# Second layer norm's moments inside expert attention: from VectorE's bn_stats to eight accumulating ScalarE passes per group

## The chip, the cores and the metric

The kernel runs on one core of a Trainium2 chip, in one launch. The metric is device time in microseconds (us) of that core; three runs of the kernel were timed and their median is given, and one further execution was taken with a profile. The engines of the core are TensorE (PE for its matmuls, PEld for its weight loads), VectorE (DVE), ScalarE (ACT), GpSimd (POOL) and SyncE (SP, which issues most DMAs). They run their own instruction streams and wait for one another on semaphores.

## The reference, cut to what matters

The input x is 32 batches of 128 tokens of 256 floats. Four layers follow one another, each behind a layer norm without weights:

```
x = x + cross_attention(layernorm(x), ctx, ctx)
x = x + expert_attention(layernorm(x))          # 8 heads, 8 value experts and 8 output experts a head, top 2 gated
x = x + cross_attention(layernorm(x) as queries, ctx, ctx, mask)
x = x + expert_ffn(layernorm(x))

def layernorm(x):
    m = mean(x, axis=-1); v = var(x, axis=-1)
    return (x - m) / sqrt(v + 1e-5)
```

In the expert attention each head computes q, k and scores, eight value projections of 128 columns which are weighted by a gate and summed to one, softmax(q k) v, and then eight output projections of 256 columns which are weighted by a second gate and added to x. When all eight heads have been added, the next layer needs mean and variance of each token's 256 values of x. These are the moments that the change is about.

## The kernel before, in words

A token lies in a partition, so x is one resident tile `X` of 128 partitions x 32 batches x 256. The expert attention walks heads (SH = 8) and, in each, groups of four batches (NG = 8, GB = 4): 64 bodies, numbered n. The weights of the next head are loaded, split into a high and a low part, and moved into place while a head runs (`split_high` on ScalarE at L860, `split_low` on GpSimd at L897).

Each engine has its own `body`, an instruction stream written out by hand; what orders them across engines is counting semaphores.

- TensorE: q and k (L1035), eight value units of 512 columns (`values`, L1046), with scores, transposes and `mix` (L1055, L1060, L1066) put between them, and then sixteen output units of 512 columns (`outputs`, L1074). The 24 value and output units of a body go round six PSUM banks (`psE`, NK = 6), so a unit waits in `e_ready` until the unit six before it has been read. The first four output units (numbers 8 to 11) come ahead of `mix(3)`, the last product of the small kind, which makes the tile C3; units 12 and 13 follow it, then 14 and 15, and so on to 23.
- VectorE: weighted sums of the value units (L971, L974), then four `bn_stats` (`measure`, L949) over the X of the group before, the softmax's reciprocal (L979), the gate times it (`gn`, L983), and then 24 weighted additions of output units to X (L995).
- ScalarE: copies and exponentials of the small tiles in the order of the list MISC, whose last entry is C3 (L879, L880), then `split_high` (L860), then the scaled copies of the four output units of the last pair of experts (L888: units 14, 15, 22, 23), two a unit.
- GpSimd: sum of the two halves of the values (L902), low parts (L907, L897), and the addition of the scaled copies to X (L911, L917, which counts `x_added`).

Body n of VectorE measures the group before it, so that GpSimd's additions to X have had time; the last group is measured behind the loops, and `merge_moments` (L1764 to L1777) turns the 6 numbers a token that `bn_stats` leaves into mean and variance in `mv`. The measurement is made in every head, and the last head's is what the next layer uses. Ahead of its additions to X VectorE waits for its own `measured`:

```python
dve.wait_ge(measured, (n + 1) * GB)
dve.wait_ge(x_added, (n + 1) * GB)
```

Of the kernel before, what the change touches and what calls it, by code (L numbers as in the profile page):

```python
# [7 lines left out]
ALU = mybir.AluOpType  # L8
ACT = mybir.ActivationFunctionType
# [19 lines left out]
def row(x, b):  # L29

    return x[:, bass.ds(b, 1), :].rearrange("p o d -> p (o d)")
# [702 lines left out]
        ins.then_inc(self.chained, 1)  # L734


def expert_attention(nc, X, mv, moments, gap, gate, const, rsc, xs, raw, W0, hw_dram, xs_dram, keep):

# [18 lines left out]
    with ExitStack() as ctx:  # L759
# [3 lines left out]
        def sem(name):  # L763
            return keep.enter_context(nc.semaphore(n + name))
# [35 lines left out]
        paired, taken = sem("paired"), sem("taken")  # L800
        x_added = sem("x_added")
        v_done, cc_done, cl_done = sem("v_done"), sem("cc_done"), sem("cl_done")
        measured, merged = sem("measured"), sem("merged")
        block = ctx.enter_context(nc.Block())

        def groups(eng, body):
# [43 lines left out]
        @block.scalar  # L850
        def _(act):
            act.sem_inc(m_free, 2)
            act.sem_inc(wh_done, NG)
            act.sem_inc(scaled, 2 * GB)

            def split_high(k, u):

                act.wait_ge(stage_in[u], (k - NG - u) * 8 + 16)
                act.wait_ge(moved[u], (k - u) * 16)
                nc.scalar.activation(split[u][0][:], stage[u][:], ACT.Copy).then_inc(wh_done, 1)  # L860

            def m_out(n, name):
                return psM[:, at[name] % 2, 0:T]

            def body(n, h, g, s, u):
                for m, name in enumerate(MISC):
                    b = int(name[1]) if len(name) == 2 else None
                    act.wait_ge(m_done, n * NM + m + 1)
                    if name == "q":
                        ins = nc.scalar.activation(qT, psM[:, m % 2, :], ACT.Copy, scale=SSCALE)  # L870
                    elif name == "k":
                        ins = nc.scalar.activation(kT, psM[:, m % 2, :], ACT.Copy)
                    elif name[0] == "S":
                        act.wait_ge(nm_done, n * GB + b + 1)
                        ins = nc.scalar.activation(pr[b][:], m_out(n, name), ACT.Exp, bias=nm[:, b:b + 1], accum_out=rs[:, b:b + 1])  # L875
                    elif name[0] == "T":
                        ins = nc.scalar.activation(pT[b][:], m_out(n, name), ACT.Copy)
                    else:
                        nc.scalar.activation(cc[b][:], m_out(n, name), ACT.Copy).then_inc(cc_done, 1)  # L879
                        ins = nc.scalar.activation(cs[b][0][:], m_out(n, name), ACT.Copy)  # L880
                    ins.then_inc(m_free, 1)
                split_high(n + NG, u)
                act.wait_ge(gn_done, n + 1)
                for b in range(GB):
                    act.wait_ge(e_done, n * NU + out_unit[b, LAST] + 1)
                    act.wait_ge(x_added, (n + NG - 1) * GB + b + 1)
                    for e in range(2):
                        nc.scalar.activation(sc[b][e], psE[:, out_unit[b, LAST] % NK, e * D:(e + 1) * D], ACT.Copy,  # L888
                                             scale=gn[:, b, 2 * LAST + e:2 * LAST + e + 1]).then_inc(scaled, 1)

            groups(act, body)

        @block.gpsimd
        def _(pool):
# [38 lines left out]
        @block.vector  # L933
        def _(dve):
            dve.sem_inc(added, OPS)
            scores_at = {0: 0, 1: 1, 4: 2, 5: 3}

            def links(h, after, s, unit, g):

                if unit in (2, 4, 6):  # L940
                    k = 3 * g + (unit - 2) // 2
                    if k < LINKS:
                        gates.link(dve, k, after, 1 - s, (h + 1) * LINKS)

            def measure(n, g):

                dve.wait_ge(x_added, (n + NG) * GB)
                for b in range(g * GB, (g + 1) * GB):
                    nc.vector.bn_stats(row(moments.rearrange("p b h k -> p b (h k)"), b), row(X, b)).then_inc(measured, 1)  # L949

            def body(n, h, after, g, s):
                dve.wait_ge(gates.chained, (h + 1) * LINKS)
                op = (n + 1) * OPS

                def scores_max(b):
                    dve.wait_ge(m_done, n * NM + at[f"S{b}"] + 1)
                    nc.vector.tensor_reduce(nm[:, b:b + 1], psM[:, at[f"S{b}"] % 2, 0:T], AX_X, ALU.max, negate=True).then_inc(nm_done, 1)  # L957

                for b in range(GB):
                    for j in range(2):  # L960
                        unit = 2 * b + j
                        if unit in scores_at:
                            scores_max(scores_at[unit])
                        links(h, after, s, unit, g)
                        dve.wait_ge(e_done, n * NU + unit + 1)
                        for e in range(SE // 2):
                            src = psE[:, unit % NK, e * SP:(e + 1) * SP]
                            w = gates.of(s, g * GB + b, 0)[:, j * (SE // 2) + e:j * (SE // 2) + e + 1]
                            acc = va[b][e % 2]
                            if j == 0 and e < 2:  # L970
                                ins = nc.vector.tensor_scalar(acc, src, w, None, ALU.mult)  # L971
                            else:
                                dve.wait_ge(added, op - 1)
                                ins = nc.vector.scalar_tensor_tensor(out=acc, in0=src, scalar=w, in1=acc, op0=ALU.mult, op1=ALU.add)  # L974
                            ins.then_inc(added, 1)
                            op = op + 1
                measure(n, (g - 1) % NG)
                dve.wait_ge(m_free, n * NM + at["S3"] + 3)
                nc.vector.reciprocal(rr[:], rs[:]).then_inc(rr_done, 1)  # L979
                dve.wait_ge(rr_done, n + 1)  # L980
                dve.wait_ge(scaled, (n + 1) * 2 * GB)
                go = gates.G[s][:, g * GB * 2:(g + 1) * GB * 2, :].rearrange("p (b k) e -> p b k e", k=2)[:, :, 1, :]
                nc.vector.tensor_tensor(gn[:], go, rr[:][:, :, None].to_broadcast([P, GB, SE]), ALU.mult).then_inc(gn_done, 1)  # L983
                dve.wait_ge(gn_done, n + 1)
                dve.wait_ge(measured, (n + 1) * GB)
                dve.wait_ge(x_added, (n + 1) * GB)
                for b0 in (0, 2):
                    for j in range(LAST):
                        dve.wait_ge(e_done, n * NU + out_unit[b0 + 1, j] + 1)
                        for e in range(2):  # L990
                            for b in (b0, b0 + 1):
                                src = psE[:, out_unit[b, j] % NK, e * D:(e + 1) * D]
                                xb = row(X, g * GB + b)
                                dve.wait_ge(added, op - 1)
                                nc.vector.scalar_tensor_tensor(out=xb, in0=src, scalar=gn[:, b, 2 * j + e:2 * j + e + 1], in1=xb,  # L995
                                                               op0=ALU.mult, op1=ALU.add).then_inc(added, 1)
                                op = op + 1

            for k in range(LINKS):
                gates.link(dve, k, 0, 0, 0)  # L1000
            with dve.Fori(0, SH // 2) as hh:
                for s in range(2):
                    h = hh * 2 + s
                    after = dve.snap((h + 1) % SH)
                    for g in range(NG):
                        body(h * NG + g, h, after, g, s)
            measure(SH * NG, NG - 1)
            dve.wait_ge(measured, (SH * NG + 1) * GB)
            merge_moments(nc, dve, moments, gap, mv, merged)

        @block.tensor
        def _(pe):
# [810 lines left out]
def build(nc, io, out):  # L1823
    with ExitStack() as keep:
        def sb(name, shape, dt=F32):
            return keep.enter_context(nc.sbuf_tensor(name, shape, dt))
# [68 lines left out]
        with ExitStack() as ctx:  # L1895
# [3 lines left out]
            W0 = [ctx.enter_context(nc.sbuf_tensor(f"W0{l}", [P, HW], F32R)) for l in range(2)]  # L1899
            with Signals(nc) as signals:  # L1900
                expert_inputs(nc, X, mv, rstd, const, selw, gate, xs_dram, xs, raw, W0, io["hw"], signals)
                expert_attention(nc, X, mv, moments, gap, gate, const, rsc, xs, raw, W0, io["hw"], xs_dram, signals)

        with ExitStack() as ctx:
            def local(name, shape):
# [63 lines left out]
```

## Time and profile before

| what | value |
|---|---|
| median of 3 runs | 3192.42 us (3187.24 to 3195.83) |
| the profiled execution's own time | 3192.55 us |
| span from its first to its last instruction | 3190.7 us |
| mean granted TensorE clock | 0.963 of full speed |
| TensorE busy with matmuls | 2962.4 us, 93% of the span |
| VectorE busy | 2333.1 us, 73% |
| ScalarE busy | 1474.0 us, 46% |
| GpSimd busy | 1459.6 us, 46% |
| expert attention, first to last matmul | 402 to 2209 us |

The profiled execution's own time is 1.85 us above its span, and 0.13 us above the median of the timed runs. Times in the rows below are us from the start of the span. "Busy" counts instructions under way; the ends of matmuls are modelled. The clock column is the TensorE clock that was granted, as a share of full speed: 1.00 is 2.4 GHz, 0.50 is 1.2 GHz.

### The profile page before, as it was taken

The page shows a single profiled execution, that of the slowest core. Times are in us where ns is not written, and L with a number is a line of the kernel's source. Part 1 is how long each engine was busy: PE and PEld are TensorE (multiplying, and loading weights), DVE is VectorE, ACT ScalarE, POOL GpSimd, SP SyncE. Part 2 cuts the span into 40 slices and gives each one's busy share as a digit, 9 for nine tenths or more (in the row PEclk, how much of TensorE's full clock was granted, in tenths as well). Part 3 has the DMA queues.
Part 4 walks back from the last instruction along what each step waited for, and adds up shares of the span by engine and source line. Part 5 has one row for each costly group of instructions (what it writes and reads, how often), then busy time and mean ns, then how long its engine had stood idle before and what let it go on. Part 6 is the DMA issues. An engine that isn't in the chain of part 4 may idle for free. (4 is left out here: it accounts for less than half of the span.)

```text
span 3190.7 us, 68587 instructions
## 1 busy us (share of the span) xinstructions
PE 2962.4 (93%) x18532; PEld 2461.2 (77%) x18532; DVE 2333.1 (73%) x6535; ACT 1474.0 (46%) x5220; POOL 1459.6 (46%) x1832
## 2 busy tenths in 40 slices
PE   5999799999999999999999999997999967999995
PEld 4777777777777777777777777776777755999995
DVE  5888487787777787777787777786899946555562
ACT  4888423333333333333333333332788812666663
POOL 3666534443344433344433343434455502666774
PEclk9999599999999999999999999998999958999998
DMA  2000412211222211211211122222000032333333
GB/s 88 15 15 12 162 53 73 73 66 57 73 73 73 73 69 53 73 73 73 73 72 53 69 73 73 73 73 79 14 13 13 10 106 62 84 79 80 85 66 79
DMA packets 111658, 205.59 MB, mean 64 GB/s; under 512 B 10369, under 2 KB 41346, under 8 KB 110850
## 3 DMA queue, kind: packets, MB, share of 16 engines
q1 hardware_dynamic: 91266, 175.97, 15.7%
q0 software_dynamic: 15360, 20.98, 4.0%
q10 hardware_dynamic: 4864, 6.82, 0.7%
q8 instruction: 54, 0.88, 0.1%
q14 instruction: 114, 0.93, 0.1%
HBM read 138.72 MB, written 31.46 MB: 53 GB/s over the span
## 5 line engine op out<-in xcount | busy, mean ns | idle before, releaser
L995 DVE SCALAR_TENSOR_TENSOR X<-ea_psE,ea_gn,X 128x256 f32<-128x256 f32 x1536 | 613.9, 476 | 40.8 <-PE ea_psE L1074 40.8
L974 DVE SCALAR_TENSOR_TENSOR raw<-ea_psE,ea_G,raw 128x128 f32<-128x128 f32 x1536 | 440.3, 342 | 27.0 <-PE ea_psE L1046 23.5
L902 POOL TENSOR_TENSOR raw<-raw 128x128 f32<-128x128 f32 x256 | 145.8, 570 | 672.3 <-DVE raw L974 672.3
L1046 PE MATMUL ea_psE<-W,xs 128*128 128x512 f32 x1536 | 409.0, 406 | 0.0
L1074 PE MATMUL ea_psE<-ea_W,ea_cs 128*128 128x512 f32 x1536 | 399.0, 406 | 9.5 <-DVE X L995 9.4
L1074 PE MATMUL ea_psE<-W,ea_cs 128*128 128x512 f32 x1536 | 399.0, 407 | 9.5 <-DVE X L995 8.9
L1046 PE MATMUL ea_psE<-ea_W,xs 128*128 128x512 f32 x1536 | 407.7, 405 | 0.0
L266 ACT ACTIVATE x_pr<-x_psS,x_nm 128x128 f32<-128x128 f32 x1024 | 367.5, 411 | 59.7 <-DVE x_nm L389 59.6
L313 POOL TENSOR_TENSOR x_pr<-x_pr,x_rr 128x512 f32<-128x512 f32 x256 | 270.3, 1066 | 251.2 <-DVE x_rr L393 251.0
L888 ACT ACTIVATE raw<-ea_psE,ea_gn 128x256 f32<-128x256 f32 x512 | 200.6, 475 | 389.8 <-PE ea_psE L1074 389.8
L1074 PEld LDWEIGHTS ea_psE<-W,ea_cs 128*128 128x128 f32 x1536 | 273.6, 188 | 100.3 <-DVE X L995 45.3
L1074 PEld LDWEIGHTS ea_psE<-ea_W,ea_cs 128*128 128x128 f32 x1536 | 273.6, 188 | 100.4 <-DVE X L995 45.3
L1046 PEld LDWEIGHTS ea_psE<-W,xs 128*128 128x128 f32 x1536 | 272.9, 189 | 50.0
L1046 PEld LDWEIGHTS ea_psE<-ea_W,xs 128*128 128x128 f32 x1536 | 272.1, 189 | 49.8
L957 DVE TENSOR_REDUCE ea_nm<-ea_psM 128x1 f32<-128x128 f32 x256 | 74.0, 289 | 306.1 <-PE ea_psM L1055 305.8
L911 POOL TENSOR_TENSOR raw<-raw 128x256 f32<-128x256 f32 x256 | 189.0, 738 | 203.2 <-ACT raw L888 203.2
L266 ACT ACTIVATION_READ_ACCUMULATOR x_pr<-x_psS,x_nm 128x1 f32 x1024 | 257.9, 252 | 0.0
L875 ACT ACTIVATE ea_pr<-ea_psM,ea_nm 128x128 f32<-128x128 f32 x256 | 94.1, 367 | 341.1 <-DVE ea_nm L957 341.1
L1666 DVE TENSOR_TENSOR ff_hs<-ff_hw,ff_hs 128x512 fp32r<-128x512 f32 x80 | 110.5, 1392 | 185.0 <-ACT ff_hs L1581 185.0
L1527 PE MATMUL ff_psH<-ff_xs,ff_W 128*128 128x256 f32 x1920 | 230.8, 280 | 4.4 <-issue 3.5
L917 POOL TENSOR_TENSOR X<-X,raw 128x256 f32 x256 | 189.1, 739 | 99.0 <-POOL raw L911 53.7
L1542 PE MATMUL ff_psY<-ff_W,ff_hs 128*128 128x256 f32 x1920 | 233.7, 280 | 0.0
(189 smaller groups left out, 5646.5 us busy)
## 6 DMA issues: line engine op xcount, KB each, us to landing
xs<-xs_dram SPq DMA_DIRECT2D x66, 1024.0 KB, 5.8
ea_stage<-in_hw SPq DMA_DIRECT2D x64, 288.0 KB, 5.7
ea_W<-ea_split SPq DMA_DIRECT2D x64, 288.0 KB, 2.6
W<-ea_split SPq DMA_DIRECT2D x64, 288.0 KB, 2.6
ff_stage<-in_fw SPq DMA_DIRECT2D x32, 512.0 KB, 4.2
x_cT<-in_ctxT SPq DMA_DIRECT2D x64, 128.0 KB, 2.0
xs_dram<-ei_xs SPq DMA_DIRECT2D x32, 256.0 KB, 2.0
X<-in_x SPq DMA_DIRECT2D x4, 1024.0 KB, 11.6
```

The costliest lines, as they stand in the source:

```text
L266: ins = nc.scalar.activation(pr[u][:, q, j, :], src[:, q, j, :], ACT.Exp, bias=nm[u][:, q, j:j + 1], accum_out=rs[u][:, q, j:j + 1])
L313: nc.gpsimd.tensor_tensor(pr[u][:, q], pr[u][:, q], rr[u][:, q, :, None].to_broadcast([P, HQ, T]), ALU.mult).then_inc(pn_ready[q], 1)
L888: nc.scalar.activation(sc[b][e], psE[:, out_unit[b, LAST] % NK, e * D:(e + 1) * D], ACT.Copy, scale=gn[:, b, 2 * LAST + e:2 * LAST + e + 1 ...
L902: nc.gpsimd.tensor_tensor(vv[b], va[b][0], va[b][1], ALU.add).then_inc(v_done, 1)
L911: nc.gpsimd.tensor_tensor(sc[b][0], sc[b][0], sc[b][1], ALU.add).then_inc(paired, 1)
L917: nc.gpsimd.tensor_tensor(xb, xb, sc[b][0], ALU.add).then_inc(x_added, 1)
L974: ins = nc.vector.scalar_tensor_tensor(out=acc, in0=src, scalar=w, in1=acc, op0=ALU.mult, op1=ALU.add)
L995: nc.vector.scalar_tensor_tensor(out=xb, in0=src, scalar=gn[:, b, 2 * j + e:2 * j + e + 1], in1=xb, op0=ALU.mult, op1=ALU.add).then_inc(ad ...
L1046: ins = nc.tensor.matmul(out, xs[u][:, b, px, c, :], W[s][pw][:, col:col + 512], start=(k == 0), stop=(k == len(PARTS) * KC - 1))
L1074: ins = nc.tensor.matmul(out, cs[b][pc][:], W[s][pw][:, col:col + 512], start=(k == 0), stop=(k == len(PARTS) - 1))
L1527: ins = nc.tensor.matmul(psH[:, q, c2, :], W[s][pw][:, c * FF + f * P:c * FF + (f + 1) * P], xs[u][px][:, c, :], start=(k == 0), stop=(k = ...
L1542: ins = nc.tensor.matmul(psY[:, u, t, :], hs[u][ph][:, f, t * P:(t + 1) * P], W[s][pw][:, col:col + D], start=(k == 0), stop=(k == FC * le ...
```

## The change: ScalarE sums and squares the rows of the group before, in one block ahead of the scaled copies

`measure` moves from VectorE's body to ScalarE's. It now stands behind `split_high` and ahead of the scaled copies. It makes a Copy of each of the group's four rows of X into a spare tile, with the row's sum as accumulator output; one small Copy of four sums to negative means; and a Square of each row with the negative mean as bias, with the sum of squares as accumulator output. It waits for its own sums and for its own negative means in between. VectorE's four `bn_stats` a body go, and the seven operations of `merge_moments` behind the loops become two. The semaphore `measured` now starts at 1 and counts one for each `measure` of ScalarE, and VectorE waits in body n for n + 2 of them ahead of its additions to X.

```diff
-def expert_attention(nc, X, mv, moments, gap, gate, const, rsc, xs, raw, W0, hw_dram, xs_dram, keep):
+def expert_attention(nc, X, mv, gate, const, rsc, xs, raw, W0, hw_dram, xs_dram, keep):
...
-        measured, merged = sem("measured"), sem("merged")
+        sums, squares, nmean = sb("sums", [P, NB]), sb("squares", [P, NB]), sb("nmean", [P, NB])
+        spare = [sb(f"spare{b}", [P, D]) for b in range(GB)]
+        summed, nmean_done, measured, merged = sem("summed"), sem("nmean_done"), sem("measured"), sem("merged")
...
             act.sem_inc(scaled, 2 * GB)
+            act.sem_inc(measured, 1)
...
+            def measure(n, g):
+
+                rows = bass.ds(g * GB, GB)
+                act.wait_ge(x_added, (n + NG) * GB)
+                act.wait_ge(measured, n + 1)
+                for b in range(GB):
+                    nc.scalar.activation(spare[b][:], row(X, g * GB + b), ACT.Copy,
+                                         accum_out=sums[:, bass.ds(g * GB + b, 1)]).then_inc(summed, 1)
+                act.wait_ge(summed, n * GB + GB)
+                nc.scalar.activation(nmean[:, rows], sums[:, rows], ACT.Copy, scale=-1.0 / D).then_inc(nmean_done, 1)
+                act.wait_ge(nmean_done, n + 1)
+                for b in range(GB):
+                    ins = nc.scalar.activation(spare[b][:], row(X, g * GB + b), ACT.Square, bias=nmean[:, bass.ds(g * GB + b, 1)],
+                                               accum_out=squares[:, bass.ds(g * GB + b, 1)])
+                ins.then_inc(measured, 1)
...
                 split_high(n + NG, u)
+                measure(n, act.snap((g + NG - 1) % NG))
                 act.wait_ge(gn_done, n + 1)
...
             groups(act, body)
+            measure(SH * NG, NG - 1)
...
-            def measure(n, g):
-
-                dve.wait_ge(x_added, (n + NG) * GB)
-                for b in range(g * GB, (g + 1) * GB):
-                    nc.vector.bn_stats(row(moments.rearrange("p b h k -> p b (h k)"), b), row(X, b)).then_inc(measured, 1)
...
-                measure(n, (g - 1) % NG)
                 dve.wait_ge(m_free, n * NM + at["S3"] + 3)
...
-                dve.wait_ge(measured, (n + 1) * GB)
+                dve.wait_ge(measured, n + 2)
                 dve.wait_ge(x_added, (n + 1) * GB)
...
-            measure(SH * NG, NG - 1)
-            dve.wait_ge(measured, (SH * NG + 1) * GB)
-            merge_moments(nc, dve, moments, gap, mv, merged)
+            dve.wait_ge(measured, SH * NG + 2)
+            nc.vector.tensor_scalar(mv[:, :, 0], nmean[:], -1.0, None, ALU.mult).then_inc(merged, 1)
+            nc.vector.tensor_scalar(mv[:, :, 1], squares[:], 1.0 / D, None, ALU.mult).then_inc(merged, 1)
+            dve.wait_ge(merged, 2)
```

## Rows read from the trace of the kernel before

**Rows 1.** The page: busy time of the engines; granted clock in 40 slices.

```profile
PE 2962.4 (93%) x18532; PEld 2461.2 (77%) x18532; DVE 2333.1 (73%) x6535; ACT 1474.0 (46%) x5220; POOL 1459.6 (46%) x1832
...
PEclk9999599999999999999999999998999958999998
```

**Rows 2.** TensorE's waits: us in total, times, longest us.

```profile
PE ea_psE L1074 <- DVE X L995: 18.3, 59, 0.3
...
PE ea_psM L1060 <- ACT ea_pr L875: 4.4, 1, 4.4
```

**Rows 3.** One group in windows: length, busy us of each engine, clock, DMA.

```profile
1506.16:1534.12 27.96, 27.81 (x130) 22.09 (x129) 20.96 (x67) 9.53 (x32) 10.83 (x17) 1.00 0.18 68
```

**Rows 4.** Timeline of that group, TensorE's weight loads: start us, us, instruction, [idle before].

```profile
1506.16 2.69 PEld L1035 LDWEIGHTS ea_psM<-xs,W 128*128 128x128 f32 x12
...
1524.75 0.42 PEld L1066 LDWEIGHTS ea_psM<-ea_pT,raw 128*128 128x128 f32 x2
...
1526.91 1.23 PEld L1074 LDWEIGHTS ea_psE<-W,ea_cs 128*128 128x128 f32 x6 [0.59 <-DVE X L995]
...
1534.12 2.68 PEld L1035 LDWEIGHTS ea_psM<-xs,ea_W 128*128 128x128 f32 x12
```

**Rows 5.** Timeline of that group, VectorE from the last value sum on.

```profile
1523.20 1.39 DVE L949 BATCH_NORM_STATS2 moments<-X 128x6 f32<-128x256 f32 x4
...
1524.51 0.16 DVE L979 RECIPROCAL ea_rr<-ea_rs 128x4 f32<-128x4 f32 x1
...
1524.80 0.19 DVE L983 TENSOR_TENSOR ea_gn<-ea_G,ea_rr 128x32 f32<-128x32 f32 x1
...
1525.20 4.79 DVE L995 SCALAR_TENSOR_TENSOR X<-ea_psE,ea_gn,X 128x256 f32<-128x256 f32 x12 [0.21 <-PE ea_psE L1074]
```

**Rows 6.** Timeline of that group, ScalarE from C3's second copy on.

```profile
1525.57 0.27 ACT L880 ACTIVATE ea_cs<-ea_psM 128x128 fp32r<-128x128 f32 x1
1525.73 0.69 ACT L860 ACTIVATE ea_split<-ea_stage 128x576 fp32r<-128x576 f32 x1
...
1527.99 1.57 ACT L888 ACTIVATE raw<-ea_psE,ea_gn 128x256 f32<-128x256 f32 x4 [1.58 <-PE ea_psE L1074]
```

**Rows 7.** Timelines of ScalarE in two earlier stages, where passes follow one another.

```profile
202.42 0.61 ACT L272 ACTIVATE x_pT<-x_psT 128x512 f32<-128x512 f32 x1
202.90 0.39 ACT L266 ACTIVATE x_pr<-x_psS,x_nm 128x128 f32<-128x128 f32 x1
203.15 0.23 ACT L266 ACTIVATION_READ_ACCUMULATOR x_pr<-x_psS,x_nm 128x1 f32 x1
203.24 0.39 ACT L266 ACTIVATE x_pr<-x_psS,x_nm 128x128 f32<-128x128 f32 x1
...
372.67 0.38 ACT L557 ACTIVATE ei_xf<-ei_psX 128x256 f32<-128x256 f32 x1
372.93 0.28 ACT L563 ACTIVATE ei_ex<-ei_psL 128x128 f32<-128x128 f32 x1
```

**Rows 8.** The expert attention's first group: TensorE's timeline, then a window with its clock.

```profile
415.81 0.45 PE L1060 MATMUL ea_psM<-consts,ea_pr 128*128 128x128 f32 x1 [4.39 <-ACT ea_pr L875]
...
419.06 1.64 PE L1046 MATMUL ea_psE<-W,xs 128*128 128x512 f32 x6
...
415.81:419.00 3.19, 3.19 (x9) 2.50 (x10) 3.05 (x13) 0.62 (x3) 0.57 (x1) 0.50 0.00 0
```

**Rows 9.** TensorE's timeline in the group of rows 3, the same stretch of work.

```profile
1513.69 0.27 PE L1060 MATMUL ea_psM<-consts,ea_pr 128*128 128x128 f32 x1
...
1515.44 1.63 PE L1046 MATMUL ea_psE<-W,xs 128*128 128x512 f32 x6
```

**Rows 10.** VectorE's timeline behind the loops, first and last operation of the final measurement.

```profile
2212.86 1.41 DVE L949 BATCH_NORM_STATS2 moments<-X 128x6 f32<-128x256 f32 x4 [3.22 <-POOL X L917]
...
2215.33 0.18 DVE L1776 TENSOR_SCALAR mv<-mv 128x32 f32<-128x32 f32 x1
```

**Rows 11.** ScalarE's groups of instructions: busy us, mean ns, idle before; one of two such.

```profile
L251 ACT ACT_TABLE_LOAD x1 | 1.3, 1283 | 29.2 <-PEq L1799 29.2
```

More of the change, by code:

```diff
@@ L1901, in build @@
                 expert_inputs(nc, X, mv, rstd, const, selw, gate, xs_dram, xs, raw, W0, io["hw"], signals)
-                expert_attention(nc, X, mv, moments, gap, gate, const, rsc, xs, raw, W0, io["hw"], xs_dram, signals)
+                expert_attention(nc, X, mv, gate, const, rsc, xs, raw, W0, io["hw"], xs_dram, signals)
         with ExitStack() as ctx:
```

## Prediction

> **What bounds the kernel now.** The busy shares come first: TensorE is busy 93% of the span and ScalarE 46% [rows 1]. Those are averages over stages, so I go on to the stage that the change touches. The trace's chain that ended last is no help, as it holds only the last few microseconds of the program. TensorE's waits are next: in the whole expert attention its output units wait 18.3 us for VectorE's additions to X, never longer than 0.3 us at a time [rows 2]. One group taken alone says the same: TensorE shows 27.81 busy us out of 27.96 at a clock of 1.00 [rows 3]. So the expert attention, 64 such groups, is bound by TensorE. Anything that lets TensorE stand still in a group is paid 64 times, and what VectorE saves is worth at most the 18.3 us that TensorE waits for it.
>
> The reader should then see how thin the cover is at one place. VectorE does its four bn_stats from 1523.20, the reciprocal and gn, and begins its additions to X at 1525.20 [rows 5]. TensorE's weight loads already stand 0.59 us for those additions ahead of output units 14 and 15, which start at 1526.91, that is 1.71 us behind the first addition [rows 4]. (Units 14 and 15 take the PSUM banks of units 8 and 9, which the first four additions empty.) From 1526.91 the rest of the outputs runs through, and the next group begins at 1534.12, which is 8.92 us behind the first addition [rows 4, 5]. Hence the next group's start follows the first addition to X: whatever delays that addition delays TensorE by as much.
>
> **What the change removes.** Four bn_stats a group, 1.39 us of VectorE [rows 5], and five small operations at the very end. The removed time is not on the path any more: VectorE could be ready for its additions at about 1523.9, but it then meets the new wait.
>
> **What it adds.** VectorE waits in body n for n + 2 counts of `measured`. The semaphore starts at 1, and the measure of the same body n on ScalarE makes it n + 2. So the wait has no group of slack. ScalarE reaches that measure, by its program order, only behind C3's two copies and split_high. C3 comes from TensorE's mix(3), whose weights are loaded at 1524.75 [rows 4]; the copies and split_high follow, the latter starting at 1525.73 and lasting 0.69 us [rows 6]. Where passes follow one another, the next starts 0.12 us ahead of the end of the one before (a pass at 372.67 lasts 0.38, the next starts at 372.93, [rows 7]). So the block starts at 1525.73 + 0.69 - 0.12 = 1526.30. That is already 1.10 us behind the moment at which VectorE used to begin its additions.
>
> How long is the block? No Copy or Square with an accumulator output runs on ScalarE in this kernel; the nearest rows are the exponentials of 128 columns with a bias operand and an accumulator read, which follow one another at 203.24 - 202.90 = 0.34 us, the read included [rows 7]. For columns: a 512-column pass holds ScalarE 202.90 - 202.42 = 0.48 us and a 256-column one 372.93 - 372.67 = 0.26 us, so 128 columns cost 0.11 [rows 7]. A pass over 256 columns with bias and read is then 0.34 + 0.11 = 0.45 us. That is the Square. The operand held per partition costs about 0.10: the four scaled copies, which have one, take 1.57 us together [rows 6], less the overhang of 0.12 a spacing of 0.36, against 0.26 without [rows 7]. So the Copy is 0.35. Eight passes: 4 x 0.35 + 4 x 0.45 = 3.20 us. Between the two halves ScalarE waits for its own results twice. I take 0.14 us for the last read's end (it lasts 0.23 and the next pass starts 0.09 behind its start, [rows 7]), 0.20 for each of the two waits (VectorE's waits on itself are 0.13 ahead of gn and 0.21 ahead of the additions, [rows 5]), and 0.20 for the small Copy (as the 0.16 and 0.19 of VectorE's small operations, [rows 5]); and 0.14 again for the last read. The block is 3.20 + 0.14 + 0.40 + 0.20 + 0.14 = 3.88 us. Its bounds: 3.5 if the waits cost next to nothing, and 6.0 if neither the reads nor the passes overlap (eight times 0.36 + 0.12 for the pass at its full length and 0.19 of the 0.23 of a read in [rows 7], with 0.7 for the middle). I stay with the spacing, which is what back-to-back rows show.
>
> With 0.21 us from the last count to VectorE's first addition (the 0.21 of [rows 5]) the additions start at 1526.30 + 3.88 + 0.21 = 1530.39 in place of 1525.20: 5.19, say 5.2 us later. What is queued behind the waiting instruction is all 24 additions; who waits for them is TensorE, from unit 14 on, as shown above, and through unit 14 also the scaled copies and GpSimd's additions, which keep their distance. ScalarE's own scaled copies come behind the block in its stream, but unit 14 is now later than the block's end, so that order costs nothing more. 64 x 5.2 = 333 us.
>
> **What TensorE's clock adds.** TensorE finishes unit 13 at about 1526.8 and now stands until 1530.39 + 1.71 = 1532.1, some 5.3 us, in each group. The trace has one standstill of this kind inside the stage: in its first group TensorE waits 4.39 us for ScalarE, and the clock in the stretch behind it is 0.50, the 1.2 GHz level [rows 8]. The price is in the rows: from the transpose to the second value unit after it took 419.06 - 415.81 = 3.25 us there and 1515.44 - 1513.69 = 1.75 us at 1.00 [rows 8, 9]. The loss is 1.50 us. As the new standstill is longer than the one that lost the clock, I count a fall in every group. The outputs behind it have no slack, since VectorE and TensorE run at the same pace there. I take 1.6 us, near that row, between nothing and 2.5 (a return to full speed that takes half as long again): 64 x 1.6 = 102 us.
>
> The Trainium skill, "TensorE: Matmul & The Clock Gate", section "Loop structure matters more than you think", sets two loops side by side: results copied out by VectorE do not break the clock's warmth, a wait between bursts of matmuls does. By its first half the sum would lack the 102 us, by its second it holds. The trace sides with the second, with the one fall of [rows 8]; that the wait is on VectorE and not on a DMA is no difference that these rows show.
>
> **The end.** The last measurement is bare in both kernels. Before it takes 2215.33 + 0.18 - 2212.86 = 2.65 us [rows 10]. After: the block, the step to VectorE and two operations of 0.2 with their wait, about 4.5 us. It adds 2 us.
>
> **Sum.** The profiled execution took 3192.55 us, 0.13 above the median of the runs, so no correction is needed: 3192.55 + 333 + 102 + 2 = 3630 us.
>
> A rule that speaks against such a move: the Trainium skill, "ScalarE: Activation LUTs", section "Rules for kernel authors", gives plain adds and multiplies to VectorE. The rows agree, with 0.35 us a batch for bn_stats against an estimate of 0.80 for the two passes; for the sum it matters only through the length of the block.
>
> **Rivals.**
>
> The clock holds (chance 0.13). The standstill is paid, the slow stretch is not: 3192.55 + 333 + 2 = 3528 us. For it: the standstill is short against the group, and the only fall seen in the stage stands in its first group. Against it: that fall came after a shorter standstill.
>
> The block is longer (0.17). Either the passes don't overlap with their reads and addresses that change from group to group cost ScalarE time at issue, so the block is near 6.0: 64 x 2.1 = 134 us more, 3764. Or Square needs another function table than the exponentials: two loads a group, of which one, 1.28 us [rows 11], lies in the block, 82 us more, 3712, and up to 3794 if the second delays the next group's exponentials. For it: Square runs nowhere in the kernel before. Against the loads: Copy between exponentials has none, with two loads in the whole program. The Trainium skill, "ScalarE: Activation LUTs", section "Table sets: the hidden batching unit", says that cheap functions are in every set, and its budget table lists square beside relu; by that the second half of this rival goes. No run so far shows it.
>
> Not slower (0.04). The place is VectorE's wait for `measured`. If it were met in advance (a count one group behind, so that only an earlier measure is wanted), the additions could start at 1523.9, and TensorE would lose its 18.3 us of waits: 3174 us. The block would then end at 1530.2, and the scaled copies of units 14 and 15, 2.2 us later than now, would free their banks just about when units 20 and 21 want them; if they miss, the time goes back to 3192 or some way above. It decides where the block ends before 1525, which it can only by starting 4 us ahead of C3. For it: ScalarE is idle for most of the group (9.53 busy us of 27.96, [rows 3]), so such a place exists. Against it: the counts and the program order as worked out above.
>
> The forecast itself has 0.66.
>
> **How the numbers follow.** The likeliest is 3630 us. Its own range: a block of 3.5 to 4.6 and a clock loss of 1.2 to 2.1 give 64 x (4.8 + 1.2) = 384 to 64 x (5.9 + 2.1) = 512, with the 2 us 3579 to 3707. The 8 in 10 takes in the clock that holds, 3528, and the longer block up to 3760. About 0.3% (10 us) is what a measurement of this kernel tells from no change; all cases but the last are slower by far more. Faster 0.02, same 0.02, slower 0.96.
>
> **What would show it.** Right: in every group VectorE's first addition at L995 has an idle time ahead of it that a ScalarE Square ended; TensorE's weight loads ahead of unit 14 show some 5 us of idle time, about 64 times, put down to VectorE's X; groups come every 34 to 35 us; the clock stands at 0.50 for a few microseconds behind each standstill; ScalarE's Copy and Square lines are spaced 0.35 and 0.45 us. Wrong: a table load in each group, passes spaced 0.6 us or more, a clock that stays at 1.00 throughout, or a standstill much under 5 us, for instance if units 14 and 15 had their banks free earlier than I read.

## Result: 14% slower, and the profile after

The changed kernel takes 3646.86 us (3644.81 to 3649.72) against 3192.43, medians of 4 runs each: a ratio of 1.1426, interval 1.1406 to 1.1445. Forecast were 3630 us and a range of 3525 to 3765.

The page of the changed kernel, busy time and granted clock, as in [rows 1]:

```profile
PE 3067.7 (84%) x18532; PEld 2567.4 (70%) x18532; DVE 2253.3 (62%) x6270; ACT 1732.7 (47%) x6325; POOL 1458.1 (40%) x1832
...
PEclk9998789898998989989898898989989995999998
```

TensorE's waits, as in [rows 2]:

```profile
PE ea_psE L1089 <- DVE X L1009: 369.0, 64, 5.8
```

VectorE's waits:

```profile
DVE X L1009 <- ACT ea_spare L880: 443.9, 64, 7.0
```

The expert attention is no longer full: TensorE waits once a group, 64 times, for VectorE's additions to X, and these wait 64 times for ScalarE's Square. The clock column is 7 to 9 tenths there, where it was 9 throughout.

One group on ScalarE, as in [rows 6] (C3's second copy, split_high, then the block):

```profile
1522.44 0.27 ACT L899 ACTIVATE ea_cs<-ea_psM 128x128 fp32r<-128x128 f32 x1
1522.60 0.69 ACT L863 ACTIVATE ea_split<-ea_stage 128x576 fp32r<-128x576 f32 x1
1523.17 0.42 ACT L874 ACTIVATE ea_spare<-X 128x256 f32 x1
...
1523.57 0.41 ACT L874 ACTIVATE ea_spare<-X 128x256 f32 x1
...
1524.68 0.19 ACT L874 ACTIVATION_READ_ACCUMULATOR ea_spare<-X  x1
1524.98 0.20 ACT L877 ACTIVATE ea_nmean<-ea_sums  x1
1525.31 0.51 ACT L880 ACTIVATE ea_spare<-X,ea_nmean 128x256 f32 x1
...
1526.80 0.49 ACT L880 ACTIVATE ea_spare<-X,ea_nmean 128x256 f32 x1
1527.19 0.19 ACT L880 ACTIVATION_READ_ACCUMULATOR ea_spare<-X,ea_nmean  x1
```

The same group on VectorE, as in [rows 5], and then TensorE's weight loads, as in [rows 4]:

```profile
1520.37 0.37 DVE L997 TENSOR_TENSOR ea_gn<-ea_G,ea_rr 128x32 f32<-128x32 f32 x1
1527.68 4.79 DVE L1009 SCALAR_TENSOR_TENSOR X<-ea_psE,ea_gn,X 128x256 f32<-128x256 f32 x12 [6.95 <-ACT ea_spare L880]
```

```profile
1521.96 1.23 PEld L1089 LDWEIGHTS ea_psE<-ea_W,ea_cs 128*128 128x128 f32 x6
1529.40 9.56 PEld L1089 LDWEIGHTS ea_psE<-ea_W,ea_cs 128*128 128x128 f32 x30 [6.21 <-DVE X L1009]
1539.00 2.69 PEld L1050 LDWEIGHTS ea_psM<-xs,W 128*128 128x128 f32 x12
```

The block runs from 1523.17 to the last read's end at 1527.38, 4.21 us; the first addition follows 0.30 later and unit 14's first weights 1.72 behind that. Against C3's second copy, that addition comes at +5.24 us; in the kernel before it came at 1525.20 - 1525.57 = -0.37 [rows 5, 6]. The delay is 5.61 us. The outputs from unit 14 on take 1539.00 - 1529.40 = 9.60 us where they took 1534.12 - 1526.91 = 7.21 [rows 4].

The group of [rows 3] to [rows 6] is one of eight short ones in the kernel before. Its neighbours start here (weight loads for q):

```profile
1478.05 2.68 PEld L1035 LDWEIGHTS ea_psM<-xs,W 128*128 128x128 f32 x12
...
1562.24 2.72 PEld L1035 LDWEIGHTS ea_psM<-xs,ea_W 128*128 128x128 f32 x12
```

They take 1506.16 - 1478.05 = 28.11 and 1562.24 - 1534.12 = 28.12 us, against 27.96; over all 64 groups the mean is 28.11. In a usual group VectorE's first addition already stands some 0.17 us later behind C3's second copy (1553.33 - 1553.52 = -0.19 in the next one), so against it the delay is 5.43 us.

The clock in that group of the changed kernel (window, its length, PE, PEld, DVE, ACT and POOL busy us, clock, DMA share, GB/s):

```profile
1527.00:1528.00 1.00, 0.00 (x0) 0.00 (x0) 0.32 (x1) 0.38 (x2) 0.00 (x0) 1.00 1.72 288
1528.00:1529.00 1.00, 0.00 (x0) 0.00 (x0) 1.00 (x4) 0.00 (x0) 0.00 (x0) 0.80 0.19 72
1529.00:1530.00 1.00, 0.60 (x2) 0.51 (x3) 1.00 (x3) 0.00 (x0) 0.00 (x0) 0.50 1.05 389
...
1534.00:1535.00 1.00, 1.00 (x4) 0.81 (x3) 0.00 (x0) 0.00 (x0) 0.72 (x2) 0.50 0.00 0
1535.00:1536.00 1.00, 1.00 (x5) 0.76 (x5) 0.99 (x3) 0.00 (x0) 0.56 (x1) 0.79 0.00 0
1536.00:1537.00 1.00, 1.00 (x6) 0.82 (x5) 0.96 (x3) 0.00 (x0) 0.00 (x0) 1.00 0.00 0
```

It falls to the 1.2 GHz level while TensorE stands, and comes back some 6 us after the work has resumed. The weight loads behind the standstill in the last four groups (start, us for 30 loads):

```profile
2552.82 8.28 PEld L1089 LDWEIGHTS ea_psE<-ea_W,ea_cs 128*128 128x128 f32 x30 [6.20 <-DVE X L1009]
2587.51 9.56 PEld L1089 LDWEIGHTS ea_psE<-ea_W,ea_cs 128*128 128x128 f32 x30 [6.21 <-DVE X L1009]
2623.48 8.72 PEld L1089 LDWEIGHTS ea_psE<-ea_W,ea_cs 128*128 128x128 f32 x30 [6.21 <-DVE X L1009]
2658.61 8.28 PEld L1089 LDWEIGHTS ea_psE<-ea_W,ea_cs 128*128 128x128 f32 x30 [6.21 <-DVE X L1009]
```

The standstill is the same 6.2 us in all, the stretch behind it is not: groups come in a cycle of three, about 34.7, 36.0 and 35.1 us. The clock tells why. In the two groups ahead of the one above, the 30 loads start at 1459.55 and 1494.68 and take 8.72 and 8.28 us, and the windows in which the clock changes are these:

```profile
1456.00:1457.00 1.00, 0.00 (x0) 0.00 (x0) 0.00 (x0) 1.00 (x6) 0.00 (x0) 0.96 0.80 309
1463.00:1464.00 1.00, 1.00 (x4) 0.77 (x4) 0.00 (x0) 0.43 (x2) 0.73 (x2) 0.63 0.00 0
...
1491.00:1492.00 1.00, 0.00 (x0) 0.00 (x0) 0.00 (x0) 1.00 (x6) 0.00 (x0) 0.53 0.67 263
...
1497.00:1498.00 1.00, 1.00 (x4) 0.81 (x3) 0.76 (x2) 0.59 (x2) 0.61 (x1) 0.56 0.10 34
```

From the shares, the clock is down from 1456.9 to 1463.7, from 1491.1 to 1497.9 and, in the group above, from 1528.6 to 1535.4. Behind the standstill TensorE works 4.2, 3.2 and 6.0 us of that at the lower level, and this part is what a group pays for.

### The profile page after: what moved, and what is told of

Its sections match the earlier page's. It is cut to its first block and busy times, and to the rows that moved or that the text cites. A ratio compares the mean times of both kernels' runs of the same rounds, so it can differ in the third digit from the quotient of the medians.

```text
span 3647.9 us, 70079 instructions
## 1 busy us (share of the span) xinstructions
PE 3067.7 (84%) x18532; PEld 2567.4 (70%) x18532; DVE 2253.3 (62%) x6270; ACT 1732.7 (47%) x6325; POOL 1458.1 (40%) x1832
## 5 line engine op out<-in xcount | busy, mean ns | idle before, releaser
L1089 PE MATMUL ea_psE<-W,ea_cs 128*128 128x512 f32 x1536 | 453.3, 452 | 184.5 <-DVE X L1009 184.5
L1089 PE MATMUL ea_psE<-ea_W,ea_cs 128*128 128x512 f32 x1536 | 452.3, 451 | 184.5 <-DVE X L1009 184.5
L1089 PEld LDWEIGHTS ea_psE<-W,ea_cs 128*128 128x128 f32 x1536 | 327.8, 221 | 275.4 <-DVE X L1009 198.6
L1089 PEld LDWEIGHTS ea_psE<-ea_W,ea_cs 128*128 128x128 f32 x1536 | 326.9, 220 | 275.2 <-DVE X L1009 198.6
L1557 PEld LDWEIGHTS ff_psY<-ff_W,ff_hs 128*128 128x128 f32 x1920 | 227.9, 188 | 0.2 <-POOL ff_hs L1646 0.2
L1542 PEld LDWEIGHTS ff_psH<-ff_xs,ff_W 128*128 128x128 f32 x1920 | 225.0, 190 | 4.3 <-issue 4.3
```

Of the source, the lines that this page charges most:

```text
L1089: ins = nc.tensor.matmul(out, cs[b][pc][:], W[s][pw][:, col:col + 512], start=(k == 0), stop=(k == len(PARTS) - 1))
L1542: ins = nc.tensor.matmul(psH[:, q, c2, :], W[s][pw][:, c * FF + f * P:c * FF + (f + 1) * P], xs[u][px][:, c, :], start=(k == 0), stop=(k = ...
L1557: ins = nc.tensor.matmul(psY[:, u, t, :], hs[u][ph][:, f, t * P:(t + 1) * P], W[s][pw][:, col:col + D], start=(k == 0), stop=(k == FC * le ...
```

## Experiments

Ratios are to the kernel before, with their 95% intervals; edits are to the changed kernel unless said otherwise.

**The wait for an older block.**

```diff
-                dve.wait_ge(measured, n + 2)
+                dve.wait_ge(measured, n + 1)
```

> The changed kernel with one edit: VectorE waits in body n for n + 1 counts of measured in place of n + 2, so for the block of the body before. Block, place and pass lengths stay. Theory (the wait is the whole cost): VectorE begins its additions when gn is there, about 1.3 us earlier than in the kernel before; TensorE stands nowhere for long, the clock stays at 1.00, and the time comes back to 3174 to 3200 us. The block still ends ahead of the scaled copies of units 14 and 15 in ScalarE's order, so these come 2 to 3 us later than before, which units 20 and 21 may or may not feel. Rival 1 (ScalarE's order costs, not VectorE's wait): at least 1 us a group stays, 3256 us or more. Rival 2 (eight passes over X slow the other engines): near 3640 us.

Measured: 3174.28 us, ratio 0.9947 (0.993 to 0.9963). All 454 us are gone, though ScalarE makes the same eight passes in the same place. So VectorE's wait is the loss; the passes and their place cost no more than what VectorE saves. What is left on TensorE's weight loads:

```profile
PEld ea_psE L1089 <- ACT raw L908: 61.3, 128, 0.8
```

These are waits of units 20 and 21 for the scaled copies of units 14 and 15, late behind the block.

**TensorE kept busy in its standstill.** The results of the added matmuls are read by nothing.

```diff
-                for j in range(2, SE // 2):
-                    outputs(0, j)
-                    outputs(1, j)
+                outputs(0, 2)
+                outputs(1, 2)
+                read("C2")
+                for k in range(20):
+                    nc.tensor.matmul(psM[:, at["C2"] % 2, :], cs[1][0][:], W[s][0][:, HW_O:HW_O + 512], start=True, stop=True)
+                outputs(0, 3)
+                outputs(1, 3)
```

> The changed kernel with 20 matmuls of 512 columns, whose result nothing reads, on TensorE between unit 13 and unit 14, so that it works through most of its standstill (20 x 0.26 = 5.2 us of 5.8). VectorE's wait and the block stay. Theory (the lower clock costs 1.5 us a group on top of the wait): the clock stays at 1.00 in the stage and 64 x 1.5 = 96 us come back, 3551 us. Rival 1 (the slow outputs behind the standstill come from something other than the clock, as VectorE's additions): 3647 us. Rival 2 (the extra matmuls end behind the release and cost what they save): between 3560 and 3650 with the clock at 1.00.

Measured: 3543.46 us, ratio 1.1102 (1.1084 to 1.1121). TensorE's wait for VectorE, a window of about one group (columns as above), and unit 14's weight loads in two groups:

```profile
PE ea_psE L1089 <- DVE X L1009: 71.0, 64, 1.1
```

```profile
1484.90:1518.62 33.72, 32.61 (x150) 25.96 (x149) 20.87 (x65) 13.52 (x49) 11.32 (x17) 1.00 0.17 58
...
1511.41 1.22 PEld L1089 LDWEIGHTS ea_psE<-W,ea_cs 128*128 128x128 f32 x6 [1.55 <-DVE X L1009]
...
1545.00 1.22 PEld L1089 LDWEIGHTS ea_psE<-W,ea_cs 128*128 128x128 f32 x6 [1.55 <-DVE X L1009]
```

The clock stays at 1.00, and 103.4 us come back with VectorE's wait untouched: 1.62 us a group is the price of the lower clock. TensorE still waits 1.1 us a group for VectorE, so the added matmuls end ahead of the release and hold nothing up. The busy time of the output matmuls agrees: 798.0 us here as in the kernel before, 905.6 in the changed kernel. The other 351 us, 5.48 a group, are the delay of the additions and the bare end; groups come 1545.00 - 1511.41 = 33.59 us apart, against 28.11 before.

**Four more Copy passes in the block.**

```diff
+        again, sums2 = [sb(f"again{b}", [P, D]) for b in range(GB)], sb("sums2", [P, NB])
...
                 act.wait_ge(nmean_done, n + 1)
+                for b in range(GB):
+                    nc.scalar.activation(again[b][:], row(X, g * GB + b), ACT.Copy,
+                                         accum_out=sums2[:, bass.ds(g * GB + b, 1)])
```

> The changed kernel with four more Copy passes with accumulator output inside the block, into tiles that nothing reads. A Copy pass takes 0.40 us in the changed kernel's trace, so the block grows by 1.60 us. Theory (each microsecond of the block is a microsecond of the group, the clock falls in every group already): 3647 + 64 x 1.6 = 3749 us. Rival 1 (part of the block is covered): less, 3700 us or below. Rival 2 (the longer standstill also costs more at the lower clock): 3780 us or more.

Measured: 3795.57 us, ratio 1.1887 (1.1868 to 1.1907). It is 148.7 us above the changed kernel, not 102, which meets the second rival's bound. TensorE's wait grew as expected:

```profile
PE ea_psE L1093 <- DVE X L1013: 470.2, 64, 7.4
```

(470.2 - 369.0) / 64 = 1.58 us a group. The remaining 0.74 is not explained by the wait; output matmuls are busy 946.9 us against 905.6, so most of it is the lower clock.

**The Square passes left out.** The variance is not computed here.

```diff
-                for b in range(GB):
-                    ins = nc.scalar.activation(spare[b][:], row(X, g * GB + b), ACT.Square, bias=nmean[:, bass.ds(g * GB + b, 1)],
-                                               accum_out=squares[:, bass.ds(g * GB + b, 1)])
-                ins.then_inc(measured, 1)
+                nc.scalar.activation(squares[:, rows], nmean[:, rows], ACT.Square).then_inc(measured, 1)
```

> The changed kernel without the four Square passes over X (one Square of four columns stands in their place, so the variance is left out). The block is shorter by 4 x 0.495 less 0.1, some 1.9 us, and TensorE's standstill falls from 5.8 to about 3.9 us. Theory, first half (block length goes to the path one for one): at least 120 us less, 3527 us, if the clock still falls in every group. Second half (the clock's part depends on the standstill): if at 3.9 us it falls in none, 96 us less again, 3431 us; I expect some groups to fall, 3450 to 3527. Rival (the wait for ScalarE's first half or its start sets the time, not the block's length): above 3560 us.

Measured: 3574.97 us, ratio 1.1196 (1.1177 to 1.1214). The theory is wrong by 48 us here, and the rival's bound is met. But the rival is wrong too:

```profile
PE ea_psE L1086 <- DVE X L1006: 248.7, 64, 3.9
```

The wait did shrink one for one, by (369.0 - 248.7) / 64 = 1.88 us; the time fell by 1.12. What ate the rest is the clock again: output matmuls are busy 951.8 us, 46 more than in the changed kernel, with a shorter standstill. So the lower clock's price is no simple function of the standstill's length. After its first groups this run's groups all come 34.1 us apart, which led to the next run.

**Two Copy passes added to that kernel.** The variance is not computed here either.

```diff
+        again, sums2 = [sb(f"again{b}", [P, D]) for b in range(GB)], sb("sums2", [P, NB])
...
+                for b in range(2):
+                    nc.scalar.activation(again[b][:], row(X, g * GB + b), ACT.Copy,
+                                         accum_out=sums2[:, bass.ds(g * GB + b, 1)])
                 act.wait_ge(summed, n * GB + GB)
```

> The kernel of the run without Square passes, with two more Copy passes with accumulator output in the block, whose results nothing reads: 0.80 us more of block. In the run without them every group took 34.13 us, of which some 31.7 would be the group at full clock and 2.4 the lower clock. Theory (the clock's return comes at a moment that does not move with the block's end, and the groups fall into step with it, so that a longer block only eats into the time spent at the lower clock): 34.13 us a group again, 3575 us. Rival (the lower clock costs 2.4 us whatever the block, or an amount that only grows with the standstill): 3575 + 64 x 0.8 = 3626 us or more.

Measured: 3578.28 us, ratio 1.1208 (1.1191 to 1.1225). TensorE's weight loads without the two passes, and then with them:

```profile
1524.55 9.61 PEld L1086 LDWEIGHTS ea_psE<-W,ea_cs 128*128 128x128 f32 x30 [4.33 <-DVE X L1006]
1534.20 2.69 PEld L1047 LDWEIGHTS ea_psM<-xs,W 128*128 128x128 f32 x12
1558.69 9.60 PEld L1086 LDWEIGHTS ea_psE<-W,ea_cs 128*128 128x128 f32 x30 [4.33 <-DVE X L1006]
```

```profile
1527.33 9.02 PEld L1090 LDWEIGHTS ea_psE<-W,ea_cs 128*128 128x128 f32 x30 [4.90 <-DVE X L1010]
1536.40 2.69 PEld L1051 LDWEIGHTS ea_psM<-xs,W 128*128 128x128 f32 x12
1561.46 9.02 PEld L1090 LDWEIGHTS ea_psE<-W,ea_cs 128*128 128x128 f32 x30 [4.91 <-DVE X L1010]
```

The two passes take 0.80 us, but 0.2 of it fills ScalarE's wait for its own sums, so the standstill is only 0.57 us longer and the rival's bound becomes 3611 us. The outputs behind it are 0.59 shorter, the group is 34.13 us in both, and the time moved by 3 us: output matmuls are busy 917.0 us against 951.8, so the lower clock gave back what the standstill took. The theory's time is met, its mechanism only in part: a return that doesn't move would come 0.6 us sooner behind the later end, and in these two groups it came 1.2 sooner, 4.9 us behind the end of the standstill and not 6.1.

**The block in ScalarE's idle time.** VectorE's wait is n + 1 here as well.

```diff
-                measure(n, act.snap((g + NG - 1) % NG))
                 act.wait_ge(gn_done, n + 1)
...
                                              scale=gn[:, b, 2 * LAST + e:2 * LAST + e + 1]).then_inc(scaled, 1)
+                    if b == 1:
+                        measure(n, act.snap((g + NG - 1) % NG))
```

> The changed kernel with the block moved: it stands between ScalarE's scaled copies of units 14 and 15 and those of units 22 and 23, where ScalarE idles some 4.3 us in the kernel before, and VectorE waits for n + 1 counts of measured (with n + 2 each side would wait for the other). Theory (what counts is where the block stands; ScalarE has the room): no wait of VectorE for a Square, a clock of 1.00, and without the 21.5 us that TensorE still waits for late scaled copies in the run with the looser wait: 3155 to 3175 us. Rival 1 (the block of 4.2 us just overfills the idle time and makes the second scaled copies and the next group's q late): 3175 to 3240 us. Rival 2 (TensorE is at its own pace already, there is nothing left to win): 3174 us, as with the looser wait.

Measured: 3131.12 us, ratio 0.9815 (0.9801 to 0.9829), better than any theory had it. ScalarE's timeline (scaled copies, first Copy, last Square, scaled copies), then the start of two groups on TensorE:

```profile
1518.74 1.57 ACT L907 ACTIVATE raw<-ea_psE,ea_gn 128x256 f32<-128x256 f32 x4 [1.19 <-PE ea_psE L1090]
1520.18 0.43 ACT L874 ACTIVATE ea_spare<-X 128x256 f32 x1
...
1523.83 0.50 ACT L880 ACTIVATE ea_spare<-X,ea_nmean 128x256 f32 x1
...
1524.32 1.57 ACT L907 ACTIVATE raw<-ea_psE,ea_gn 128x256 f32<-128x256 f32 x4
```

```profile
1497.30 2.69 PEld L1051 LDWEIGHTS ea_psM<-xs,ea_W 128*128 128x128 f32 x12
...
1524.50 2.69 PEld L1051 LDWEIGHTS ea_psM<-xs,ea_W 128*128 128x128 f32 x12
```

No weight load of TensorE waits for VectorE's X or for ScalarE's scaled copies in this run, and a group takes 27.2 us against 28.1.

**VectorE's bn_stats kept, but early** (edit to the kernel before):

```diff
             def measure(n, g):
-                dve.wait_ge(x_added, (n + NG) * GB)
+                dve.wait_ge(x_added, (n + NG - 1) * GB)
...
+                measure(n, (g - 2) % NG)
                 for b in range(GB):
...
-                measure(n, (g - 1) % NG)
...
-            measure(SH * NG, NG - 1)
-            dve.wait_ge(measured, (SH * NG + 1) * GB)
+            measure(SH * NG, NG - 2)
+            measure(SH * NG + 1, NG - 1)
+            dve.wait_ge(measured, (SH * NG + 2) * GB)
```

> The kernel before with its bn_stats kept on VectorE but moved to the start of the body, where VectorE idles 3.8 us, and measuring the group before the one before, so that GpSimd's additions are long done. Two groups are measured behind the loops in place of one. Theory (what the change could give is only VectorE's 1.39 us ahead of its additions, worth TensorE's 18.3 us of waits): 3192 - 18.3 + 1.4 = 3175 us, no ScalarE needed. Rival (VectorE's removed work is worth nothing, and the looser wait's run is faster for another reason): 3192 us.

Measured: 3136.30 us, ratio 0.9828 (0.9815 to 0.9842). The gain in the groups needs no ScalarE, as they take 27.2 us here too:

```profile
1499.72 2.69 PEld L1036 LDWEIGHTS ea_psM<-xs,ea_W 128*128 128x128 f32 x12
...
1526.92 2.69 PEld L1036 LDWEIGHTS ea_psM<-xs,ea_W 128*128 128x128 f32 x12
```

The two intervals overlap; what the block in ScalarE's idle time may be better by, 5 us in the medians, lies outside the groups. Forecast were 3175 us. Both runs are faster than both kernels, than the kernel before by under 2%.

## Why the prediction was right, and which step of it missed

- *The wait has no slack, and every group's start follows the first addition to X.* Shown: the loss vanishes with one count of slack, the standstill occurs 64 times, and the start of unit 14 stands 1.72 us behind the first addition (1.71 forecast).
- *Where the block starts.* Split_high held ScalarE for 0.57 us, as forecast.
- *The block's length.* 4.21 us where 3.88 were forecast. The passes follow one another at 0.40 (Copy) and 0.49 (Square) us, not 0.35 and 0.45; the two waits of ScalarE on itself were shorter than the 0.20 taken, 0.11 and 0.13. The delay became 5.61 us for 5.2 in the group forecast from, and 5.5 on average, as that group was a short one. With no idle time in between, each 0.05 a pass was 0.4 a group.
- *The clock.* It fell in each of the 64 groups, at 1.62 us a group on average, with 1.6 forecast, and shown by the run that kept TensorE busy. But the constant price behind it was wrong: at full clock a group takes 33.59 us, so the cycle of 34.7, 36.0 and 35.1 pays 1.1, 2.4 and 1.5 for 3.2, 6.0 and 4.2 us of work at the lower level, and the price rose with the shorter standstill as well as with the longer one. That the mean fell so near is luck in part.
- *The end.* From GpSimd's last addition to X, ScalarE's block and two small VectorE operations took 2671.10 to 2675.45, 4.35 us for 4.5 forecast.
- *The table load* of the longer-block rival did not occur: the changed kernel has the same two loads in all. The Trainium skill, "ScalarE: Activation LUTs", section "Table sets: the hidden batching unit", says that cheap functions such as copy are in every set, and its table of precision budgets lists square beside relu; these two loads agree with it.
- *The step that failed: "what VectorE saves is worth at most the 18.3 us that TensorE waits for it".* It was worth 55 to 60 us in the last two runs. The 18.3 was read from the waits of matmuls, whose ends are modelled. The weight loads of the same units told more in the same trace of the kernel before:

```profile
PEld ea_psE L1074 <- DVE X L995: 90.6, 192, 0.8
```

  That is 1.4 us a group, of which 0.9 came back (28.11 us a group before, 27.2 in the last two runs), 58 us in all. The rival's 3174 us and the 3174.28 of the looser wait agree only because late scaled copies took back what was not counted.
- The sum, 64 x 5.2 + 64 x 1.6 + 2 = 437, came out at 454 us. The delay, 5.5 us a group for 5.2, is most of the difference, and the block's length is most of the delay's.

## What to carry to other kernels

Moving work to an engine that is idle half the time gains nothing if the new place in its order stands behind something late and an engine on the path waits for it at once; look for the idle stretch in the timeline, and for how old a result the reader can do with. The same eight passes cost 454 us, or gained some 60, by where they stood and by one count of a wait. Where TensorE is nearly full, read its weight loads' waits beside its matmuls'.

## What the runs showed of the hardware beyond that

- An accumulating pass over 256 columns from SBUF holds ScalarE for 0.40 us (Copy, no operand held per partition) or 0.49 us (Square, bias per partition), its read included.
- A loop that stands still once a round can fall into step with the clock's falls and returns: 34.13 us a group in two kernels whose standstills differ by 0.57 us, a cycle of 34.7, 36.0 and 35.1 in the changed kernel. In such a loop a longer or shorter wait says little about its own cost until TensorE is kept busy. What a group pays goes by how much work falls on the stretch at the lower level: 3.2, 4.2 or 6.0 us behind equal standstills in the changed kernel. What sets the moments of the fall and the return was not tested by itself.
